# Zero-padded scores of 128 rows and a filler matmul ahead of each weighing group, in one layer of an eight-layer transformer kernel

**Profiler page.** How to read it: one execution, slowest core, us unless ns; L and a number is a source line. 1 busy time by engine, 2 the same in 40 slices (tenths; PEclk the granted TensorE clock), 3 DMA queues, 4 the chain that set the end, 5 groups by cost and what they waited for, 6 DMA issues and landing times. The chain is left out here.

```text
span 4851.8 us, 57226 instructions
## 1 busy us (share of the span) xinstructions
PE 4059.2 (84%) x17041; PEld 2402.6 (50%) x17186; DVE 2646.3 (55%) x7749; ACT 1505.9 (31%) x2940; POOL 345.6 (7%) x344
## 2 busy tenths in 40 slices
PE   5448899999999999989999969849598572999778
PEld 4335544544445444446666545538565351444454
DVE  3468878878878865532222222144343636999311
ACT  2114444444444444432222220035332124000211
POOL 0000000000000000000000002011000000455100
PEclk7579999999999999985555558855597555999655
DMA  0103344343434344410000010000100003000000
GB/s 8 45 18 101 91 95 95 78 106 79 103 87 96 85 101 106 108 30 18 13 15 13 15 67 0 1 2 0 25 4 1 0 1 87 0 0 0 1 4 5
DMA packets 139231, 206.77 MB, mean 43 GB/s; under 512 B 34146, under 2 KB 118066, under 8 KB 133751
## 3 DMA queue, kind: packets, MB, share of 16 engines
q1 hardware_dynamic: 138999, 203.99, 17.6%
HBM read 114.61 MB, written 10.03 MB: 26 GB/s over the span
## 5 line engine op out<-in xcount | busy, mean ns | idle before, releaser
L1248 PE MATMUL psum<-pk_W,pk_kv 128*128 128x512 f32 (+1 forms) x2560 | 1203.5, 552 | 10.0 <-issue 9.9
L1479 DVE SCALAR_TENSOR_TENSOR pk_W<-psum,pk_E 128x512 f32<-128x512 f32 (+1 forms) x1280 | 810.5, 633 | 439.3 <-ACT pk_E L1346 406.8
L1346 ACT ACTIVATE pk_E<-psum 128x512 f32<-128x512 f32 (+1 forms) x1280 | 709.1, 555 | 1003.4 <-PE psum L1238 1000.2
L1248 PEld LDWEIGHTS psum<-pk_W,pk_kv 128*128 128x128 f32 x2560 | 465.2, 191 | 173.8 <-issue 27.0
L1237 PE MATMUL psum<-pk_stack,pk_spread 128*128 128x512 bf16 (+1 forms) x1171 | 420.4, 359 | 80.4 <-DVE pk_W L1479 53.4
L2469 PE MATMUL psum<-tree_w,tree_x 128*128 128x512 bf16 x1692 | 381.6, 380 | 113.7 <-PEq L120 91.6
L1238 PE MATMUL psum<-pk_stack,pk_spread 128*128 128x512 bf16 (+1 forms) x1280 | 459.2, 359 | 17.6 <-DMA pk_stack<-pk_marks 9.3
L1237 PEld LDWEIGHTS psum<-pk_stack,pk_spread 128*128 128x128 bf16 x1280 | 125.0, 98 | 444.6 <-DVE pk_W L1479 349.1
L2469 PEld LDWEIGHTS psum<-tree_w,tree_x 128*128 (+1 forms) x1728 | 168.3, 99 | 313.8 <-issue 123.3
L2540 DVE COPY_PREDICATED leaf_acc<-leaf_path,psum 128x512 f32<-128x512 uint32 x468 | 310.1, 729 | 5.5 <-PE psum L2469 2.7
L808 PE MATMUL psum<-peer_kv,peer_qT 64*128 64x128 f32 (+4 forms) x320 | 242.0, 860 | 5.9 <-DVE peer_v L1043 3.4
(11 more groups left out here) (510 smaller groups left out, 5488.0 us busy)
## 6 DMA issues: line engine op xcount, KB each, us to landing
pk_kv<-in_kv SPq DMA_DIRECT2D x40, 2048.0 KB, 7.8
pk_stack<-pk_parts SPq DMA_DIRECT2D x768, 64.0 KB, 2.5
pk_stack<-pk_marks SPq DMA_DIRECT2D x256, 64.0 KB, 2.6
peer_kv<-peer_kept SPq DMA_DIRECT2D x32, 288.0 KB, 2.8
peer_kept<-pk_made SPq DMA_DIRECT2D x32, 256.0 KB, 2.1
tree_weights_x<-in_tree_w SPq DMA_DIRECT2D x32, 256.0 KB, 4.7
pk_stack<-pk_parts SPq DMA_DIRECT2D x192, 32.0 KB, 2.0
dft_cos<-in_cos SPq DMA_DIRECT2D x1, 2596.5 KB
```

The costliest lines, as they stand in the source:

```text
L1248: nc.tensor.matmul(ps[:, 4, 0:N], kv[:, k % 2, c, :], W[:, n % 3, 0:N], start=(c == 0), stop=(c == CHUNKS - 1)).then_inc(acc_done, 1)
L1346: nc.scalar.activation(E[:, n % 2, 0:width(k)], ps[:, 2 + n % 2, 0:width(k)], ACT.Exp).then_inc(e_made, 1)
L1479: nc.vector.scalar_tensor_tensor(W[:, n % 3, 0:width(k)], ps[:, n % 2, 0:width(k)], TOP + 0.5, E[:, n % 2, 0:width(k)], ALU.is_gt, ALU.mul ...
```

**Starting point.**

| what | value |
|---|---|
| median of 3 runs | 4871.13 us (4862.09 to 4876.69) |
| the profiled execution, its own time | 4853.52 us |
| its span, first to last instruction | 4851.8 us |
| mean granted TensorE clock over the span | 0.782 of full speed |
| busy share of the span: TensorE, VectorE, ScalarE, GpSimd | 84%, 55%, 31%, 7% |

**Computes.**

```python
q = (x @ Wq)                      # 8 heads of 64, scaled by 64 ** -0.5
score = q @ k.T, masked to earlier tokens and the token itself
out = softmax(score) @ v          # per head
h = h + concat(out of the heads) @ Wo
```

**Change tried.** The queries and keys of a score get 128 rows in place of 64. `qT` becomes a buffer `qT_padded` of 128 partitions whose rows 64 to 127 are set to zero once. `kT` becomes the whole tile `kv`, so rows 64 to 127 of the moving operand are the values; they meet zeros, and the sum is the same. A second new buffer `fill`, 128 partitions of 512 bf16 ones, is set once. In front of each weighing group a matmul of `fill` with itself (128 rows, 64 columns of weights, 512 moving columns) goes into partitions 64 to 127 of PSUM bank 5, which nothing reads before it is overwritten. It stands behind the waits of the weighing group.

```diff
-        self.qT = st.sb("qT", [self.dq, 2, SEQ], kind)
+        if fetches:
+            self.qT = st.sb("qT", [self.dq, 2, SEQ], kind)
...
-        self.kT = self.kv[0:D, :, :]
+        self.kT = self.kv[:, :, :]
+        self.qT = st.sb("qT_padded", [P, 2, SEQ])
+        self.fill = st.sb("fill", [P, BANK], BF16)
+
+    def begin(self):
+        super().begin()
+        set_stage(self.nc, "peer_q_padding", [(self.qT[D:P, :, :], 0.0)])
+        set_stage(self.nc, "peer_fill", [(self.fill[:, :], 1.0)])
...
-        nc.vector.tensor_scalar(self.qT[:, u, lo:hi], ps[0:D, 0, 0:hi - lo], 0.125, None, ALU.mult
+        nc.vector.tensor_scalar(self.qT[0:D, u, lo:hi], ps[0:D, 0, 0:hi - lo], 0.125, None, ALU.mult
...
         pe.wait_ge(self.p_copied, self.BEGIN + CH * n + c + 1)
+        nc.tensor.matmul(ps[D:P, 5, :], self.fill[:, 0:D], self.fill[:, :], start=True, stop=True)
         for m in range(c + 1):
```

**Effect.** The edit saved 3.7% of the run time.

The changed kernel takes 4686.49 us (median of 4 runs, 4660.47 to 4713.24); the kernel before, timed beside it on the same chip, 4868.53 (4862.09 to 4876.69). The ratio is 0.9626, with a 95% interval of 0.9557 to 0.9694: 3.7% faster. The forecast was 4680. The profiled execution took 4705.49 us, span 4703.7, mean clock 0.826.

What follows compares the result with a forecast made beforehand. TensorE alone, at half clock, was taken to bound the attention. Heads -203, boundaries -22, set-up +2, falls +25, start +5 sum to -193: 4853.5 to 4660, forecast 4680 by the median, range 4610 to 4800.

Steps and rivals of the forecast that it cites:

- The clock does not follow the busy time: Attention heads: shapes of matmuls, not busy time, separate stretches at clock 0.50 (99% busy) from 1.00 (98% busy).
- It rises in the run S2, T0, S3: In each head, padding makes these one run of 128-row work of 384, 128 and 512 columns; the clock rises there.
- the first rival: In the 32 heads the clock stays at 1.2 GHz, fillers are pure cost: +106, 4977 by the median; chance 0.10.
- Price of a head at the full level: One attention head: 10.6 - 0.4 + 2.2 + 1.1 = 13.5 us, a gain of 6.34, times 32 = 203 us.
- Fillers, five at 0.435 us: Ahead of a head's weighing groups: 0.225 streaming plus 0.21 for shape changes each, +2.2 us a head.
- The stall ahead of T3: In each head T3 waits 1.1 us for the VectorE and ScalarE chain, which does not follow TensorE's clock.
- Falls of the clock: In the heads, stall, 64-row matmuls and narrow groups let the clock fall, low 14% of the time: +25 us.
- Boundaries: At sample boundaries, twenty projection tiles go from 2.45 to 1.37 us if the clock is still up: -22 us.
- Set-up: Before the first fetch, two more memsets on GpSimd lie on the path: +2.1 us, or 4.2 with 1.80 each.
- Loads of weights: Score records in a head: loads between equal 128-row shapes are hidden, costing nothing; by the skill's rule 61 us in all.
- second rival: The clock swings in each head, falling at the stall before T3: 17.0 us a head, 4772 by the median; chance 0.18.

**Why the prediction was right, and where it was not.**

Forecast 4680, measured 4686; its sum for the stage was -195 (without the set-up), measured -196.3. The mechanism held, but that the sums agree within 2 us is in part luck. Taken by place, with the 25 us of falls spread over the 32 heads, the forecast's terms give a gain of 155.6 us for the 28 intervals inside the samples, 33.2 for the three that hold a sample's end, and 6 for the start and the tail of the stage; measured are 175.4, 15.5 and 5.4. Point by point:

- **The clock does not follow the busy time.** Shown: 0.50 with TensorE busy 150.00 of 150 us (fillers alone), 1.00 at 18.35 of 20 (after). The Trainium skill, TensorE: Matmul & The Clock Gate, "Part 1: The HAM clock gate", has the clock follow how busy the engine has been; these rows disagree with that as it stands, since the busier of the two stretches is the slow one. That the clock follows the shapes of the matmuls, as the forecast had it, holds for the padding (64, 96 and 128 rows); shapes alone do not settle it, since the same eight fillers raised it at one place and not at another.
- **It rises in the run S2, T0, S3.** Shown, by the timeline with padding alone (S3 at 1.29 us; all 20 rises of that stage in S3 or right behind it) and by the two kernels that pad S2 and S3 or the others. That padded zeros might not count, which spoke for the first rival, fell with the padding alone.
- **Price of a head at the full level, 13.5 us: 13.14.** Its work without fillers was put at 10.6 - 0.4 = 10.2 us and is 13.14 - 1.74 - 0.83 = 10.57; fillers (2.2 against 1.74, next point) and stall (1.1 against 0.83) came out below and more than made up for it. Without fillers the same terms give 10.2 + 1.5 = 11.7; measured 11.75, which is 10.57 of work and a stall of 1.18, two misses of some 0.3 that cancel.
- **Fillers, five at 0.435 us: four at 0.44, one at nothing.** A head takes 13.14 - 11.75 = 1.39 us more with them; they also fill 1.18 - 0.83 = 0.35 of the stall, so their work is 1.74, over four groups 0.44 each. The term that was mis-sized is the fifth, ahead of W4: the range for its change of shape went down to 0, but its 0.225 of streaming was taken for granted. It runs beside W4, whose weights lie in the other 64 columns (both at 2255.93).
- **The stall ahead of T3, 1.1 us: 0.83.** It is the chain over VectorE and ScalarE, as forecast; 23.1 us in all.
- **Falls of the clock, +25: 24, but elsewhere, so that the size is luck.** Two heads of 17.70 us cost 2 x 4.56 = 9.1. The three intervals from S4 to S4 that hold a sample's end take 31.36, 31.23 and 23.97 us (clock 0.61, 0.54 and 0.91 in the stretches of 20 us shown above); against the third the first two lose 14.7. The heads hold better than I took them to, the boundaries worse.
- **Boundaries, -22 for four.** By the forecast's terms the three intervals should have lost 3 x 6.34 + 0.75 x 22 = 35.5 us. They lost 15.5 (102.1 before, 86.6 now). Of the missing 20.0, 14.7 are the falls just told, and before two of the three were not wholly at the low clock (31.32 and 34.26 against 36.49, 7.4 in all); the two together are 22.1, a little more than what is missing.
- **Set-up, +2.1: +2.2.**
- **Loads of weights, nothing.** With 0.19 us shown for each of ten score records a head would have taken 13.5 + 1.9 = 15.4 us; it takes 13.14. So the rule of "Part 3: Packing small matmuls" of the same page of the Trainium skill, that loads overlap only where the row group differs, is not borne out by equal 128-row shapes here.

**The step that was wrong, though the time held,** is the share that I gave to the fillers. The forecast put the swinging head (second rival, 17 us) down as what happens if the fillers do not hold, and I expected 4770 of padding alone. The swing is there without them, in 4 heads of 7, but a head that swings takes 14.9 to 16.5 us and one that holds 11.75, without the fillers' 1.39. Over the stage the fillers gain 502.2 - 490.7 = 11.5 us net: they save 8 x 3.1 + 8 x 4.7 - 9.1 = 53 us of falls in the heads and cost 32 x 1.39 = 44. The medians do not tell these two kernels apart. The fillers do hold the clock, but they stand where they cost nearly what they save.

That the padding *is necessary* was never the forecast's claim, but it was my theory in the experiments (the eight fillers without padding were expected to stay at 0.50), and it is wrong: eight fillers ahead of T3 raise the clock with 64-row scores.

**What to carry to other kernels.**

Where TensorE is busy all the time at half clock, look at the shapes of its matmuls, and at what stands beside what, ahead of anything else. Filling up with zeros the rows over which the wide float32 matmuls sum, from 64 to 128, gave 3.5% here; filling them to 96 gave 0.6%. Eight fillers ahead of the one wait of a head gave 4.7% without any padding. On top of the padding they were free and worth another 1.5%, while with 64-row scores fillers at places where TensorE did not wait cost 1.0 to 2.6%. Judge such a change by the stage's own stretch and clock, since the clock of untouched stages moved the span by 30 us from one execution to the next.

**What was not expected of the hardware.**

- Eight bf16 matmuls of 128 rows in one run raised the clock ahead of T3 (12.08 us a head) and left it at 0.50 ahead of W0 (21.17), with all other matmuls the same; 64 or 128 columns of weights made no difference to that.
- A matmul of 64 columns of weights and the first of a group in the other 64 columns start at the same time (2255.93) and the group ends no later than without it: 1.45 us from S'1 to S2 with and without the filler. This is rows of one group and different columns.
- With eight fillers ahead of T3, TensorE idles 0.52 us in each head and no head falls; with two it idles 1.02 and 9 of 28 fall; with none 1.18 and more than half do. But with full-width fillers at the weighing groups the stall is 1.08 us and none falls. The stall's length alone does not decide it.
- The clock of the first layers was 0.67 in one execution and 0.52 in another of code that does the same: 33.5 us.
